# Latent attention, experts, softmax over heads and int8 output in one block, with one stream for each 128-token tile

**Trace summary.** How to read it: one execution, slowest core, us unless ns; L and a number is a source line. 1 busy time by engine, 2 the same in 40 slices (tenths; PEclk the granted TensorE clock), 3 DMA queues, 4 the chain that set the end, 5 groups by cost and what they waited for, 6 DMA issues and landing times. The chain is left out here.

```text
span 423.0 us, 7482 instructions; the slowest of 8 cores (418.2 to 423.0 us)
## 1 busy us (share of the span) xinstructions
PE 352.8 (83%) x2729; PEld 213.8 (51%) x2729; DVE 267.2 (63%) x751; ACT 183.8 (43%) x417; POOL 101.2 (24%) x142
## 2 busy tenths in 40 slices
PE   4999637878999989998879978987799978889783
PEld 2634214854654558786534444443666635544341
DVE  1517999586899444544675797328987636349814
ACT  1226390147875821122455356634678613433101
POOL 1007836182044421201112111124000001301710
PEclk9999868698899999999999999999899999989965
DMA  5999100010000000000460000000000000000000
GB/s 129 221 301 255 30 1 0 2 31 4 0 2 2 3 2 0 2 1 0 116 171 31 0 2 2 2 0 2 2 0 2 2 0 2 1 2 0 2 0 13
DMA packets 15548, 14.11 MB, mean 33 GB/s; under 512 B 7931, under 2 KB 13080, under 8 KB 15192
## 3 DMA queue, kind: packets, MB, share of 16 engines
q1 hardware_dynamic: 15224, 13.54, 12.0%
q10 hardware_dynamic: 288, 0.10, 0.1%
HBM read 13.50 MB, written 0.13 MB: 32 GB/s over the span
## 5 line engine op out<-in xcount | busy, mean ns | idle before, releaser
L153 PE MATMUL P<-identb 128*128 128x512 bf16 x203 | 55.0, 422 | 7.6 <-DVE L0x_sc L824 7.2
L153 PEld LDWEIGHTS P<-identb 128*128 128x128 bf16 x203 | 20.7, 106 | 35.3 <-issue 18.3
L1901 PE MATMUL P<-mid_buf,arena 128*128 128x256 f32 x128 | 28.6, 380 | 1.3 <-DVE mid_ot L2306 1.3
L564 POOL TENSOR_TENSOR L0x_prod<-L0x_qs,L0x_kg 128x1536 f32<-128x1536 f32 x6 | 20.6, 3458 | 27.8 <-ACT L0x_qs L753 26.4
L1901 PEld LDWEIGHTS P<-mid_buf,arena 128*128 128x128 f32 x128 | 24.1, 190 | 5.0 <-DVE mid_ot L2306 1.5
L2301 DVE TENSOR_REDUCE mid_nm<-P 128x4 f32<-128x616 f32 x32 | 23.7, 785 | 1.6 <-PE P L1956 1.4
L2209 DVE TENSOR_REDUCE mid_nm<-P 128x2 f32<-128x768 f32 (+3 forms) x22 | 23.2, 1107 | 1.5 <-PE P L1821 1.5
L2063 ACT ACTIVATE mid_buf<-P 128x1024 f32<-128x1024 f32 x20 | 19.1, 1027 | 5.6 <-PE P L1837 3.6
L1077 ACT ACTIVATE L2f_prob<-P,L2f_nm 128x512 f32<-128x512 f32 (+1 forms) x32 | 17.7, 593 | 7.8 <-DVE L2f_nm L1190 7.6
L959 PE MATMUL P<-L2f_ks,L2f_qs 128*128 128x512 bf16 (+1 forms) x96 | 17.8, 327 | 3.2 <-DVE L2f_qs L1167 1.6
L567 DVE CUSTOM_DVE_ANT_0 L0x_prod<-P,L0x_kg 128x96 f32<-128x96 f32 x96 | 17.3, 253 | 4.3 <-ACT L0x_qs L753 3.6
(11 more groups left out here) (534 smaller groups left out, 834.7 us busy)
## 6 DMA issues: line engine op xcount, KB each, us to landing
arena<-in_L0m_w SPq DMA_DIRECT2D x1, 2048.0 KB, 11.7
arena<-in_L0m_w SPq DMA_DIRECT2D x1, 1024.0 KB, 15.0
L2m_w<-in_L2m_w SPq DMA_DIRECT2D x1, 640.0 KB, 5.7
L0x_on<-in_L0x_woh SPq DMA_DIRECT2D x1, 512.0 KB, 7.4
mid_vf<-in_L0f_va SPq DMA_DIRECT2D x1, 512.0 KB, 5.0
mid_maxsel<-in_maxsel SPq DMA_DIRECT2D x1, 320.0 KB, 3.1
arena<-in_L2m_w SPq DMA_DIRECT2D x1, 320.0 KB, 4.2
L0x_prod<-in_x SPq DMA_DIRECT2D x1, 256.0 KB, 3.2
```

The source lines that it names most:

```text
L153: nc.tensor.matmul(G["P"][:, bank, :].rearrange("p (n c) -> p n c", n=4), G["identb"][:], G["identb"][:].unsqueeze(1).to_broadcast([128, 4 ...
L564: ops.tensor_tensor(out[:], q, key.unsqueeze(1).to_broadcast([128, H, 96]), ALU.mult).then_inc(*S.prod_pool.up())
L1901: m = mm(P[:, bank, HALF * half:HALF * half + HALF], w1[:, e, half * 512 + h * 128:half * 512 + h * 128 + 128], hm[b][:, e], start=e == 0, ...
```

**Starting point.**

| | before |
|---|---|
| median of 3 runs | 425.17 us (424.54 to 425.37) |
| profiled execution: its time | 424.82 us |
| profiled execution: span of the slowest core | 423.0 us (cores 418.2 to 423.0) |
| PE matmul busy | 352.8 us (83%), 2729 instructions |
| DVE busy | 267.2 us (63%), 751 instructions |
| ACT busy | 183.8 us (43%), 417 instructions |
| POOL busy | 101.2 us (24%), 142 instructions |

**Computes.**

```python
# L2 FFN block, first half: causal attention over a 16-wide latent, 16 heads
h = rmsnorm(x, w_ln1)
q = h @ Wq                                  # 16 heads of 32 plain + 32 rotated
latent, k_rope = split(h @ Wkva, 16)        # k = [latent @ Wkvb, rope(k_rope)], v from the latent
x = x + softmax(causal(q @ k.T / 8)) @ v @ Wo
# L2 FFN block, second half: 8 experts (best 2) and a shared one
xn = rmsnorm(x, w_ln2)
x = x + shared(xn) + sum_of_best_two(softmax(xn @ Wgate + bias), (silu(xn @ Wg) * (xn @ Wu)) @ Wd)
# L3 cross attention with 154 context keys, 16 heads of 8: softmax over the HEADS
q, k, v = layernorm(x) @ Wq.T, ctx @ Wk.T, ctx @ Wv.T
x = x + (softmax(q @ k.T / sqrt(8), axis=heads) @ v) @ Wo.T
# L3 FFN: int8 product
n = layernorm(x); s = max(|n|) / 127        # for each token
x = x + (round(n / s) @ int8(rhs)) * s * rhs_scale
```

**Change tried.** The four phases become one, `phase_tail`. Its steps stand in one list, `STEPS_tail`, written as kind, layer (l latent, e experts, o over heads, q output), stream (the tile, 0 or 1), number and PSUM bank; each engine takes its steps from the list in that order. The steps of stream 0's later layers stand between those of stream 1's earlier ones. Norms have tokens on partitions: the sum of squares comes with the square on ScalarE, the root is taken by VectorE on four columns or one. The norm weights are multiplied into the projection weights on GpSimd. In the softmax over heads the queries of a tile go in two strips of 64 with the first 128 keys (`a`, `b`), and the last 26 keys in strips of 32 rows (`r`); the head sums are a tree of adds on GpSimd, and VectorE multiplies by the reciprocals. ScalarE loads one table, at the start of the block.

```diff
         phases = [phase_window(nc, G, D), phase_middle(nc, G, D),
-                  phase_latent_heads(nc, G, D), phase_experts(nc, G, D, "L2m"),
-                  phase_over_heads(nc, G, D), phase_output(nc, G, D)]
+                  phase_tail(nc, G, D)]
```

From the list of steps (a fifth of it: the start, the place where stream 0 leaves the latent attention, and the end):

```diff
+STEPS_tail = """fo.l@7 xo.l.1 gr.e xo.l.0 ra.q@6 cfo.l kv.o@5 qb.q gn.l pw.o@7 cw.o xk.o
...
+    xy.e.0 ex.l.1.5 va.l.1.1 mo.l.1.4 sc.l.1.6@2 ex.l.1.4 tp.l.1.5@4 mo.l.1.6 n.e.0@6 ce.l.1.5 tp.l.1.4@0 sq.e.0
+    sc.l.1.7@4 ce.l.1.4 rs.e.0 ex.l.1.6 va.l.1.2 mo.l.1.7 dg.e.0 rb.e.0@1 tp.l.1.6@2 r1.e.0 ex.l.1.7 ce.l.1.6
...
+    xq.o.1 h1.o.1 sp.o.1 rp1.o.1 s5.o.1 rp2.o.1 t1.o.1@7 nr.o.0.a c1.o.1 sc.o.1.a@0 sm.o.0.b va.o.0.a@7
+    to.o.1.a sc.o.1.r@2 nr.o.0.b ex.o.1.a sc.o.1.b@0 sm.o.1.a to.o.1.r va.o.0.b dm.15.6@4 to.o.1.b ex.o.1.r sm.o.0.r
+    nr.o.0.r ex.o.1.b nr.o.1.a va.o.0.r sm.o.1.b nr.o.1.b va.o.1.a@6 on.o.0 o.o.0@7 x.o.0 va.o.1.b sm.o.1.r
+    n.q.0@7 sq.q.0 nr.o.1.r rs.q.0 va.o.1.r qa.q.0 tq.q.0@5 on.o.1 cq.q.0 o.o.1@6 pr.q.0@5 x.o.1
+    yr.q.0 n.q.1@6 dm.17.7@4 sq.q.1 rs.q.1 qa.q.1 tq.q.1@7 cq.q.1 pr.q.1@7 yr.q.1""".split()
```

The steps that the text below speaks of (GpSimd's, ScalarE's and VectorE's):

```diff
+                if kind == "gn":
+                    pool.wait_ge(*S.done("cfo", L))
+                    flat = w[:].rearrange("p h c -> p (h c)")
+                    ops.tensor_scalar(flat, flat, gain[:, 0:1], None, ALU.mult)
+                    ops.tensor_scalar(wkk[:], wkk[:], gain[:, 0:1], None, ALU.mult).then_inc(*S.up(s))
...
+                elif kind == "kp":
+                    pool.wait_ge(*S.done("kc", L, s[2]))
+                    k, r, at = k32[b][:], kr[b][:], [ks[i][:, cols(b)] for i in range(3)]
+                    link(pool, ops.tensor_copy(at[1], k), pstep)
+                    link(pool, ops.tensor_tensor(r, k, at[1], ALU.subtract), pstep)
+                    link(pool, ops.tensor_copy(at[0], r), pstep)
+                    ops.tensor_tensor(at[2], r, at[0], ALU.subtract).then_inc(*S.up(s))
...
+                elif kind == "sm":
+                    pool.wait_ge(*S.done("ex", L, s[2], n))
+                    ex, q = exo[b][n], 32 if n == "r" else 64
+                    t = tree[b][:, :, 0:q]
+                    if n != "a":
+                        pool.wait_ge(*S.done("nr", L, s[2], {"b": "a", "r": "b"}[n]))
+                    link(pool, ops.tensor_tensor(t, ex[:, 0:8], ex[:, 8:16], ALU.add), pstep)
+                    link(pool, ops.tensor_tensor(t[:, 0:4], t[:, 0:4], t[:, 4:8], ALU.add), pstep)
+                    link(pool, ops.tensor_tensor(t[:, 0:2], t[:, 0:2], t[:, 2:4], ALU.add), pstep)
+                    ops.tensor_tensor(t[:, 0], t[:, 0], t[:, 1], ALU.add).then_inc(*S.up(s))
...
+                elif kind == "ex" and L == "l":
+                    p, bank, width = int(n), S.bank["sc", L, s[2], n], TO * (b + 1)
+                    act.wait_ge(*S.done("mo", L, s[2], n))
...
+                    for e in range(2):
+                        src = P[:, bank + e, 0:width] if b else P[:, bank, TO * e:TO * e + TO]
+                        m = ops.activation(probs(b, p)[:, e, :], src, ACT.Exp, bias=nm[b][:, 2 * p + e:2 * p + e + 1], scale=-1.0)
+                    m.then_inc(*S.up(s))
+                elif kind == "ce":
+                    p, bank, width = int(n), S.bank["tp", L, s[2], n], TO * (b + 1)
+                    act.wait_ge(*S.done("tp", L, s[2], n))
...
+                    src = P[:, bank:bank + 2, :] if b else P[:, bank, :].rearrange("p (e t) -> p e t", e=2)
+                    ops.copy(turns(b, p), src).then_inc(*S.up(s))
...
+                elif kind == "to":
+                    dve.wait_ge(*S.done("sc", L, s[2], n))
+                    bank, q = S.bank["sc", L, s[2], n], 32 if n == "r" else 64
+                    at = P[:, bank:bank + 2, 0:8 * q].rearrange("p e (s q) -> p e s q", q=q)
+                    link(dve, ops.tensor_reduce(topo[b][n], at.rearrange("p e s q -> p q e s"), AX.XY, ALU.max), vstep)
+                    ops.tensor_tensor(exo[b][n].rearrange("p (e s) q -> p e s q", e=2), at,
+                                      topo[b][n].unsqueeze(1).unsqueeze(1).to_broadcast([128, 2, 8, q]), ALU.subtract).then_inc(*S.up(s))
+                elif kind == "nr":
+                    q = 32 if n == "r" else 64
+                    dve.wait_ge(*S.done("sm", L, s[2], n))
+                    link(dve, ops.reciprocal(reco[b][n], tree[b][:, 0, 0:q]), vstep)
+                    ops.tensor_tensor(exo[b][n], exo[b][n], reco[b][n].unsqueeze(1).to_broadcast([128, H, q]), ALU.mult).then_inc(*S.up(s))
```

More of the change, by code:

```diff
@@ L1588, in __init__ @@
             first = self.bank[step]
-            used = (first, first + 1) if step[0] in ("R", "U", "S") or step[:2] == ("n", "t") else (first,)
+            used = (first, first + 1) if self.wide(step) else (first,)
             self.waits[step] = sorted({last[k] for k in used if k in last})
@@ new lines, with phase_tail @@
+PROBS, TURNED = (2, 2), (4, 4)
+def phase_tail(nc, G, D):
+    ph = Phase(nc, "tail", G)
+    P, keep, sb = G["P"], ph.keep, ph.sb
+    X, X2, Y2, Z2, HALF = G["X"], G["X2"], G["Y2"], G["Z2"], T // 2
+    PAD, E, NC, ROUND = 160, 8, 5, 1.5 * 2.0 ** 23
+    wqT, woh = ph.late("wqT", [128, 4, C]), ph.late("woh", [128, 4, C])
+    wkT, wvT = ph.late("wkT", [128, 4, 64]), ph.late("wvT", [128, 4, 128])
+    w, wkk, wo = ph.late("w", [128, H, 48]), ph.late("wkk", [128, 272]), ph.late("wo", [128, 2, C])
+    cos, sin = ph.late("cos", [128, QO, 32]), ph.late("sin", [128, QO, 32])
+    ck, sk = ph.late("ck", [128, T]), ph.late("sk", [128, T])
+    mask = ph.late("mask", [128, T + TO], BF16)
+    own, vl = ph.late("own", [128, 2]), ph.late("vl", [128, QT, 32])
+    gain = ph.late("gain", [128, 1])
+    ld_fold = ph.load_late("ld_fold", [(wqT[:], D["L2f_wqT"]), (wkT[:], D["L2f_wkT"]), (wvT[:], D["L2f_wvT"]), (woh[:], D["L2f_woh"])])
+    ld_l = ph.load_late("ld_l", [(gain[:], D["L2_w_ln1"]), (w[:, :, 0:32], D["L2f_wqr"]), (wkk[:, 0:128], D["L2f_wka"]), (wkk[:, 128:256], D["L2f_wkb"]),
+                                 (wkk[:, 256:272], D["L2f_wlat"]), (ck[:], D["L2f_ck"]), (sk[:], D["L2f_sk"]), (vl[:], D["L2f_va"]), (own[:], D["own"]),
+                                 (cos[:], D["L2f_cos"]), (sin[:], D["L2f_sin"]), (mask[:], D["L2f_mask"])])
+    router, prio, sel = ph.late("router", [128, E]), ph.late("prio", [128, QO, E]), ph.late("sel", [128, 4, 128], BF16)
+    gain2, ebias = ph.late("gain2", [128, 1]), ph.late("ebias", [128, QO, E])
+    w1, w2 = ph.late("w1", [128, NC, 2, 128]), ph.late("w2", [128, NC, C])
+    ld_e = ph.load_late("ld_e", [(gain2[:], D["L2_w_ln2"]), (router[:], D["L2m_router"]), (prio[:], D["L2m_prio"]), (sel[:], D["L2m_sel"]),
+                                 (ebias[:], D["L2m_ebias"]), (w1[:], D["L2m_w1"]), (w2[:], D["L2m_w2"])])
+    wqo, wkv, woo, rhs = keep("wq", [128, C]), keep("wkv", [128, 2, C]), keep("wo", [128, C]), keep("rhs", [128, C])
+    ld_o = ph.load("ld_o", [(wkv[:], D["L3x_wkv"]), (wqo[:], D["L3x_wq"]), (woo[:], D["L3x_wo"]), (rhs[:], D["L3f_rhs"])])
+    yield
+    S = TailPlan(ph, STEPS_tail)
+    vstep, astep, pstep, strips, cleared, made = (ph.count(n) for n in ("vstep", "astep", "pstep", "strips", "cleared", "made"))
+    two = lambda name, shape, dt=F32: [sb(f"{name}{b}", shape, dt) for b in range(2)]
+    nwl, nwe, nwo, nwq = sb("nwl", [128, 144]), sb("nwe", [128, 128 + E]), sb("nwo", [128, 256]), sb("nwq", [128, 256])
+    scaler = sb("scaler", [128, 128])
+    ss, v4, y4, a4, c4, so = (two(n, [128, 4]) for n in ("ss", "v4", "y4", "a4", "c4", "so"))
+    sink, diag, k32, kr = two("sink", [128, 2, 128]), two("diag", [128, 3, 128]), two("k32", [128, HALF]), two("kr", [128, HALF])
+    spare = two("spare", [128, 2048])
+    part_of = lambda first, n, c: [spare[b][:, first:first + n * c].rearrange("p (n c) -> p n c", n=n) for b in range(2)]
+    q32, qr, back = part_of(0, H, 48), part_of(768, H, 48), part_of(1536, H, 32)
+    me, tanh, part, gated = part_of(0, 4, 128), part_of(512, 2, 128), part_of(768, 2, 128), part_of(1024, NC, 128)
+    qx, qs = two("qx", [128, 2, H, 2, 64], BF16), [[sb(f"qs{b}{p}", [128, H, 128], BF16) for p in range(2)] for b in range(2)]
+    ks = [sb(f"ks{i}", [128, T], BF16) for i in range(3)]
+    nm = two("nm", [128, H])
+    work = [sb(f"work{b}", [128, (PROBS[b] + TURNED[b]) * 512 * (b + 1)]) for b in range(2)]
+    ring = lambda b, i: work[b][:, 512 * (b + 1) * i:512 * (b + 1) * (i + 1)].rearrange("p (e t) -> p e t", e=2)
+    ot, rec, on, ont = two("ot", [128, 16, 32]), two("rec", [128, 16]), two("on", [128, 2, 4, 2, 16]), two("ont", [128, 256])
+    lg, eq, hot, lg2, hot2 = (two(n, [128, 1, E]) for n in ("lg", "eq", "hot", "lg2", "hot2"))
+    mx, top, mx2, e2, r2 = (two(n, [128, 1]) for n in ("mx", "top", "mx2", "e2", "r2"))
+    hp, hott = two("hp", [128, 1, 128], BF16), two("hott", [128, 128], BF16)
+    kx, xk, xkr, kso = sb("kx", [128, 2, H, 64], BF16), sb("xk", [128, 2 * H, 8]), sb("xkr", [128, 2 * H, 8]), sb("kso", [128, 8, PAD], BF16)
```

(58 more changed lines are left out.)

1505 lines of the change are left out of this document (569 added, 936 removed).

**Outcome.** Change in run time: -0.36%.

The changed kernel takes 423.44 us (median of 9 runs, 422.71 to 424.05) against 425.05 us of the kernel before (median of 9 runs on the same chips). The ratio is 0.9964, 95% interval 0.9953 to 0.9976: faster by 0.36%, some 1.6 us, where 21 us were forecast.

A forecast was written before the change was run, and what follows sets the result against it. Four serial stages bound by chains of dependent steps, the latent attention nearer to throughput; 25 + 44 + 13 + 31 + 12 = 125 us against 146, so 425 - 21 = 404 us, 80% range 393 to 417 us.

The forecast's parts named there:

- Preparation: Start of the tail: 27 us to about 25; no wait for the norm, but gain and key split on GpSimd.
- Latent attention: Attention stage: 41 us to 44; same scores and exponentials, ScalarE fills, taking all evictions, about 13 us instead of 9.3.
- Experts: Expert stage: 21 us to about 13; only the second tile's chain in view, 128 columns instead of 256.
- Head softmax: Head-softmax stage: 43 us to about 31; sums leave TensorE (7.4 us), GpSimd tree sums some 17 us, partly overlapped.
- Output: Last stage: 14 us to about 12, at half the width.
- The way to be slower, which was named,: Tail: GpSimd's sums and VectorE's SBUF work delay each other, overlap is lost, about 432 us; chance of slower 0.11.

**Why the forecast of 404 us was wrong.**

The changed kernel runs its last four stages as two interleaved streams, one for each 128-token tile. It was forecast at 404 us (393 to 417) and took 423.4, against 425.0 before. The main cause: the streams do save time in the later stages (14.1 us on one core: experts 1.9, head softmax 8.6, output 3.6), but the first two stages give 13.2 us back, of which 6.4 us lie in a serial start. A variant of the changed kernel that differs only in that start (gains multiplied on VectorE, most of the padding cleared later, the int8 transposes behind the folding) took 416.7 us, 0.9821 of the time before (0.9803 to 0.9839; the changed kernel: 0.9964), with the attention, experts and head softmax as long as they were (within 0.4 us). That start is the largest single loss, some 6 us of the 19 by which the forecast missed; the other 13 lie in stages of which the forecast expected too much.

**Preparation, forecast 25 us, took 32.6 (before: 26.2).** This is the step that failed worst, and the forecast had the fact in hand: it noted that the gain multiply goes to GpSimd, and called that compensated by a norm that needn't be waited for. It priced the operation and not its place: ahead of it in GpSimd's order, from the stage's start, stand 5.7 us of copies, memsets and a small scaling, and behind it waits the folding of the weights, on which the projections depend. GpSimd needed 2.24 us for 768 columns that VectorE multiplies in 0.62 us. The first folding matmul ran 8.9 us after the stage's start, and in the variant 3.8 us after it. TensorE waited 2.7 and 2.2 us, and over the 10 us from the end of the first wait its granted clock had a mean of 0.66: four folding matmuls took 2.77 us for 1.45 at full clock. With 21 fillers in those two waits, and nothing else, the clock stayed at 1.00, the first stretch was 2 us shorter, so 2 of the 6.4 us were the clock, and the kernel took 421.8 us (0.9938 of the time before). 2.77 to 1.45 is close to the ratio of the two levels, 1.2 and 2.4 GHz. The Trainium skill, "TensorE: Matmul & The Clock Gate", Part 1 on the clock gate, has the level follow from how busy the engine has been of late; the trace agrees, as the waits alone lowered it and fillers alone kept it up.

**Latent attention, forecast 44 us, took 46.8 (before: 40.0), and ScalarE's fill isn't what made it long.** The forecast said that ScalarE fills, as it takes all evictions. (Its product was wrong, 24 times 0.587 us is 14.1 us and not 13, but the evictions took 12.7.) ScalarE did rise, from 24.4 to 36.9 us of work, and over the first 13.8 us it was busy for 13.7. But with half of the evictions on VectorE the stage took 48.6 us, with the second tile's turned queries copied on VectorE 46.6, and with ScalarE's work unchanged and part of TensorE's score work left out for the second tile (TensorE busy 3.1 us less) 44.5, so 2.4 us less. There TensorE's work sets most of the pace: for 10 us in the middle of the stage it never stood still. TensorE has 6.1 us more to do than before, 42.8 for 36.7 us; new in the stage are the first tile's experts (2.7 us) and the second tile's turned queries (2.4 us), and the transposes and weighted sums are 2.5 us longer for the same result. The forecast counted that the first tile's experts disappear from view; it didn't count that they reappear inside a stage that it called itself "nearer to throughput". They cost little there, though: with the first tile's experts taken out of the attention again, TensorE had 4.9 us less to do in its last part and the stage was only 1.4 us shorter. So the first tile's experts are 1.4 of the 6.8 us that the attention grew by. The runs don't divide the other 5.4 us.

**Experts, forecast 13 us, took 18.4 (before: 20.3).** The forecast took half the columns for two thirds of the time. The stage is a chain of small dependent steps: most VectorE steps of the gate take 0.17 us on a 128x8 tile now and took 0.17 to 0.18 us on 128x16 before, so half the width saves almost nothing per step. Taking one tile's chain out of view doesn't help when the other's is nearly as long as the two side by side were. This is read from the two traces; no run changed it alone.

**Head softmax, forecast 31 us, took 34.5 (before: 43.1).** The mechanism held: TensorE lost the head sums (11.1 us in the trace of before, of which the forecast counted 7.4), GpSimd got the tree, and with that 15.2 us of work over the stage. Its four steps follow each other, 1.3 to 1.9, 0.7, 0.45 and 0.3 us for 64 queries, and the chain of work that ended last passes through them again and again. One stretch of it in the changed kernel (start, length, what):

```profile
390.91 1.94 POOL tail_tree L1924
392.85 0.07 issue
392.92 0.73 POOL tail_tree L1925
```

TensorE has less to do meanwhile, and its mean granted clock falls from 0.92 to 0.80. Whether the sums are better off on VectorE or TensorE wasn't tried, and no run separates what the 3.5 us above the forecast are made of.

**Output, forecast 12 us against 14, a gain of 2.** It gained more: 7.5 us to its last VectorE step against 11.1, and 10.2 us to the end of the span. A wait is left in it: 17 fillers stand ahead of the last int8 transpose, which began 0.7 us after its values were ready, and 1.8 us after them on one core of the run with fillers at the start, whose output stage grew to 8.4 to 8.6 us on five cores and took back about half of what that start had won.

**The way to be slower, which was named,** was contention of GpSimd and VectorE for SBUF. It is real, and it acts in the place that failed: a VectorE multiply of 768 columns took 3.00 us beside GpSimd's memsets and 0.62 us without, a scaling of 128 columns 2.14 us where it takes 0.36. It acts in the head softmax as well: a one-column VectorE step that otherwise takes 0.16 us took 1.18 us beside the first add of a tree. The runs don't say what all of it costs. Moving the gains to VectorE while the memsets stayed hardly changed the start (31.3 to 32.3 us to the scores for 32.5 to 33.4), as the fixed order held TensorE behind another chain. And the overlap was not lost, as the forecast of the slower case had it: with both tiles side by side through the experts and the head softmax behind them, the kernel took 1.0402 of the time before (1.0377 to 1.0427). The Trainium skill, "SBUF — State Buffer", section on the two separate sides, calls the port pair that GpSimd shares with VectorE, where that runs in a 2-port mode or has two SBUF inputs, an exclusive lock rather than a bandwidth split: the blocked one waits out the other's whole instruction. 3.00 us for 0.62 agrees in kind: the multiply ended 0.4 us behind a memset of 1280 columns. It sat through four whole memsets in a row, though, no row shows in which mode it ran, and this row alone doesn't tell a lock from a strong slowing.

Added up in the forecast's own terms, preparation missed by 7.6 us, attention by 2.8, experts by 5.4, head softmax by 3.5, and the output came 1.8 better: 17.5 us of the 19 between 404 and 423. In the profiled executions the slowest core begins the four stages at 279.6 us against 278.0 before, which is about the rest. Four of the five terms missed to the same side, and the range allowed for 13 us above the forecast.

Not settled: how much of the loss with both tiles side by side is overlap, and how much the lower clock (0.67 against 0.80) and the other order; what the other 5.4 us of the attention are; whether the head sums would cost less on another engine; and what the output would take with fewer fillers.

**What to carry to other kernels.**

When stages are merged into one block with fixed orders, write down for the block's first microseconds what each engine must finish before TensorE has its first work of substance: clearing of padding belongs behind it, and a gain multiply on the engine that does it in 0.62 us rather than 2.24. A stream that is overlapped into another stage has a price there, and the engine's busy share of the whole stage doesn't give it: here 4.9 us of TensorE work in the attention's last part cost 1.4 us, while 3.1 us of score work cost 2.4. And test a faster start on what both tiles wait for: here the first scores 6.4 us earlier for the first tile alone left the kernel at 1.0008 of the time before (0.9964 without it), and with both tiles earlier it was 0.9821. Fillers need the same care: with 17 of them ahead of the last int8 transpose it began 0.7 to 1.8 us after its values were ready.

**What the runs showed of the hardware.**

- A GpSimd multiply of a 128x768 f32 tile by one column took 2.24 us, VectorE 0.62 us: 3.6 times. In the head sums an addition of 512 columns f32 cost GpSimd 1.26 to 1.27 us three times, and 1.93 us where it began beside a VectorE multiply of two SBUF tiles; a one-column VectorE step of 0.16 us took 1.18 us beside such an addition.
- Memsets count too. They read nothing, yet beside them a VectorE tensor_scalar (f32, SBUF to SBUF) took 3.00 us in place of 0.62, and another 2.14 in place of 0.36.
- Most of VectorE's small dependent steps took 0.15 to 0.18 us each, on tiles of 16, 8, 2 and 1 columns alike.
- With two waits of 2.7 and 2.2 us in TensorE's order the granted clock had a mean of 0.66 over the 10 us from the end of the first; 21 fillers in them kept it at 1.00 and were worth 2 us of the first stretch and some 1.1 us of the kernel's time.
- The same 17 fillers of 512 columns in the output stage took 4.93 us at a mean granted clock of 0.78 and 6.01 us at 0.63.
